# Graph attention with layer norm: the 1/sqrt of the variances as a power on GpSimd, and the check of bounds moved there

## The chip, the cores and the metric

One NeuronCore of a Trainium2 chip runs the whole kernel. The metric is device time in microseconds (us) of one execution. The engines are called PE (TensorE matmul; PEld is its weight load), DVE (VectorE), ACT (ScalarE), POOL (GpSimd) and SP (SyncE, which here issues nearly all DMAs); a name with a q, as SPq or DVEq, is the sequencer that feeds the engine.

## The reference

There are 16 graphs ("batches") of 1024 nodes with 256 features. The reference gives five relations, but the inputs' adjacency is 0 or 1, so only relation 1 can be selected. Cut to what matters:

```python
e_struct = einsum('bid,bjd,rd->bijr', x, x, a_rel)
e_time   = einsum('bijt,rt->bijr', cos(adj[..., None] * time_w), t_rel)
e        = leaky_relu(e_struct + e_time, 0.2)
alpha    = softmax(where(adj selects r, e[..., r], -9e15), axis=-1)
z        = x + einsum('bij,bjd->bid', alpha, x)
out      = (z - mean(z)) / sqrt(var(z) + 1e-5)      # over the 256 features
```

## The kernel before

The work is tiled by 128 rows: 8 tiles in a batch, 128 tiles in all. Every engine runs its own program of steps q; in step q it handles tile q, or a tile some steps ahead or behind. The first 16 tiles and the last 16 are written out; the 96 between are a hardware loop over pairs of batches (16 steps in its body, 6 rounds). There is no scheduler: the order on each engine is the order of the code, and engines wait for each other through semaphores alone.

Scores of a batch are a symmetric matrix; PE computes the upper blocks in `multiply_scores` (12 steps ahead), ACT and DVE make the leaky ReLU of them, and `transpose_scores` (ps_sT) turns blocks to fill the lower ones. DVE adds the mask (`mask_scores`), ACT takes exponentials, ACT and DVE split the probabilities into a high and a low part (pT_hi, pT_lo), and PE multiplies them with the split x in `attend` (ps_o, 24 matmuls of 258 columns). `attend` of a batch's first tile waits until all 8 tiles of that batch's x are split (x_hi, x_lo).

DVE then divides by the row sum and adds x (`invert`, `add_x`, line 651, which gives y and its row sum), and ACT sums the squares (`row_squares`). For a whole batch at a time DVE makes 1/sqrt of the 8 variances by an integer first guess and three Newton steps: eleven small instructions and one for the shift, in `normaliser`, spread over seven places in each of the steps 3 and 4 of the next batch (a step's number here is q modulo 8). In step 4 DVE also runs `check_batch`: six small instructions that test the softmax sums, the peak score and the squares against bounds; at the very end a general path is taken if any was out of bounds. The last batch's eight tiles are normalised in two parts of 6 and 2 tiles by `normaliser_of_last`.

In step 5 DVE takes the greatest score of the next batch (`column_maximum`), PE turns it (`turn_maximum`, L873) ahead of that step's `attend`, and in step 6 DVE reduces it to `neg_max`.

POOL's step q is: `convert` of the adjacency of tile q+4 into bits (L409; it waits for the loads, for the mask's DMA transpose and for ps_sT of tile q), `split_x` of tile q+7 (L415 x_hi, L417 x_lo), and in steps 5, 6 and 7 the normalisation itself, `apply_norm` (L423), three, three and two tiles. SP stores half a batch after POOL's applies, in steps 6 and 7, and behind a store in its queue stand the next adjacency load and the next `turn_mask`, the DMA transpose of the mask.

Of the kernel before, what the change touches and what calls it, by code (L numbers as in the profile page):

```python
# [6 lines left out]
ALU = mybir.AluOpType  # L7
ACT = mybir.ActivationFunctionType
AX_X = mybir.AxisListType.X
# [6 lines left out]
P = 128  # L16
# [25 lines left out]
PLACES = 7  # L42
# [53 lines left out]
def relation_attention(nc: bass.Bass, x: bass.AP, adj: bass.AP, a_rel: bass.AP, t_rel: bass.AP, time_w: bass.AP,  # L96
# [15 lines left out]
    with ExitStack() as ctx:  # L112
# [45 lines left out]
        shift = sb("shift", [P, 2, TILES])  # L158
        newton = sb("newton", [P, TILES])
        good = sb("good", [P, TILES + 1])  # L160
        all_good = sb("all_good", [P, TILES + 1])
# [81 lines left out]
        good_step = sem("good_step")  # L243
        norm_step = sem("norm_step")
        norm_ready = sem("norm_ready")
        applied = sem("applied")
# [66 lines left out]
        def x_target(g, loop):  # L313

            if early(g, loop) and g // 2 % 2 == 1:
                return ps_o[:, 1, :].rearrange("p (k t i) -> p k t i", k=DC, t=2)
            return ps_x

# [77 lines left out]
        def _(pool):  # L396
# [23 lines left out]
            def apply_norm(g, loop, part=0):  # L420
                half, c = g // TILES % 2, g % TILES
                until_all(pool, loop, (norm_ready, g // TILES + 1 + part, 2))
                pool.tensor_scalar(y[:, half, c, :], y[:, half, c, :], rstd[:, half, c:c + 1], shift[:, half, c:c + 1],  # L423
                                   ALU.mult, ALU.add).then_inc(applied, 1)

            def step(q, loop):
# [14 lines left out]
            for c in POOL_APPLIES[1]:  # L441
                apply_norm(ALL - TILES + c, None, part=1)

        @block.scalar
        def _(act):
# [50 lines left out]
            def apply_last(part):  # L496
                act.wait_ge(norm_ready, B + part)
# [54 lines left out]
        def _(dve):  # L552
            def newton_rsqrt(k, result, value, tmp, scale=1.0 / D ** 3):
                if k == 0:
                    return dve.tensor_scalar(value, value, scale, EPS, ALU.mult, ALU.add)
                if k == 1:
                    return dve.tensor_scalar(result.bitcast(I32), value.bitcast(I32), -0.5, RSQRT_MAGIC, ALU.mult, ALU.add)
                if k % 3 == 2:
                    return dve.tensor_tensor(tmp, result, result, ALU.mult)
                if k % 3 == 0:  # L560
                    return dve.scalar_tensor_tensor(out=tmp, in0=tmp, scalar=-0.5, in1=value, op0=ALU.mult, op1=ALU.mult)  # L561
                return dve.scalar_tensor_tensor(out=result, in0=tmp, scalar=1.5, in1=result, op0=ALU.add, op1=ALU.mult)

            def parameters():
                dve.memset(ones[:], 1.0).then_inc(setup_step, 1)
                dve.memset(all_good[:], 1.0).then_inc(setup_step, 1)
# [5 lines left out]
                dve.wait_ge(setup_step, R + 5)  # L572

            def angles():
                count = R + 5
# [65 lines left out]
            def batch_maximum(n, loop):  # L641
                until(dve, max_turned, n + 1, loop, 2)
# [12 lines left out]
            def normaliser(q, place, loop):  # L655

                k = (q % TILES - 3) * PLACES + place
                n = q // TILES - 1
                if not 0 <= k <= NEWTON_OPS or not present(n * TILES, loop) or n == B - 1:
                    return  # L660
                half = n % 2
                sums, var = row_sums[:, half * TILES:(half + 1) * TILES], squared[:, half, :]
                if k == 0:
                    until(dve, squared_ready, (n + 1) * TILES, loop, PAIR)
                else:
                    until(dve, norm_step, n * NEWTON_OPS + k, loop, 2 * NEWTON_OPS)
                if k < NEWTON_OPS:
                    newton_rsqrt(k, rstd[:, half, :], var, newton[:]).then_inc(norm_step, 1)
                else:
                    dve.scalar_tensor_tensor(out=shift[:, half, :], in0=sums, scalar=-1.0 / D, in1=rstd[:, half, :],  # L670
# [280 lines left out]
```

## Time and profile before

| what | us |
|---|---|
| median of 3 runs | 730.81 (727.54 to 731.15) |
| the profiled execution's own time | 728.62 |
| its span in the trace | 726.8 |
| busy: PE, DVE, ACT, POOL | 698.7, 609.0, 529.4, 456.4 |
| mean granted TensorE clock | 0.992 of full speed |

The median is what a comparison uses; the profiled execution is one run, and all times of the trace count from the start of its span. 1.8 us of its time lie outside the span.

### The profile page before, as it was taken

What the parts mean: (1) busy time and instruction counts of PE and PEld (TensorE: products, weight loads), DVE (VectorE), ACT (ScalarE), POOL (GpSimd) and SP (SyncE); (2) the same over time, 40 slices, a digit from 0 to 9 for tenths busy, and PEclk for the clock granted to TensorE, in tenths of its full rate; (3) what the DMA queues carried; (4) which work ended last, traced back from release to release, by engine and by line L of the source; (5) the groups of instructions that cost most, each with busy time, mean ns of one, the idle gap of its engine ahead of it and who ended that gap; (6) DMA issues with size and microseconds to landing.
All of it is one profiled execution on the core that took longest, in us unless ns stands there. A gap on an engine that the chain in (4) does not pass through costs nothing.

```text
span 726.8 us, 18542 instructions
## 1 busy us (share of the span) xinstructions
PE 698.7 (96%) x5416; PEld 667.3 (92%) x5416; DVE 609.0 (84%) x1572; ACT 529.4 (73%) x1018; POOL 456.4 (63%) x514
## 2 busy tenths in 40 slices
PE   7799999999999999999999999999999999999794
PEld 7699999999999999999999999999999999999794
DVE  4787898888879988798887998798897988898674
ACT  5577787777777777777777777776877777777663
POOL 2656567594864768557583666747667385766940
PEclk9999999999999999999999999999999999999998
DMA  5976658487675866659476595756757477585612
GB/s 134 292 224 181 173 179 227 154 225 202 181 205 172 236 189 194 186 164 258 162 220 182 161 257 155 227 184 184 229 159 221 148 224 202 178 215 146 177 41 88
DMA packets 149756, 136.99 MB, mean 188 GB/s; under 512 B 84160, under 2 KB 133312, under 8 KB 149696
## 3 DMA queue, kind: packets, MB, share of 16 engines
q1 hardware_dynamic: 148384, 136.35, 64.2%
q8 instruction: 17, 0.28, 0.2%
q14 instruction: 43, 0.35, 0.1%
q10 hardware_dynamic: 1312, 0.01, 0.1%
HBM read 100.67 MB, written 16.78 MB: 162 GB/s over the span
## 4 chain that ended last, share of the span: by engine, by line
PE 69%; DVE 15%; issue 9%; POOL 3%; ACT 2%; DVEq 1%; DMA 0%; SPq 0%; ACTq 0%; POOLq 0%
PE ps_o L863 37%; PE ps_scores L841 21%; PE ps_sT L826 5%; DVE pT_lo L611 4%; DVE probs L606 3%; PE ps_x L851 3%; PE ps_sT L827 3%; DVE ax_lo L620 2%; DVE newton L561 1%; DVE leaky L633 1%; POOL y L423 1%; DVE y L651 1%; ACT pT_hi L457 1%; POOL x_hi L415 1%; POOL bits L409 1%
## 5 line engine op out<-in xcount | busy, mean ns | idle before, releaser
L863 PE MATMUL ps_o<-x_hi,pT_hi 128*128 128x258 f32 x1024 | 299.1, 292 | 6.9 <-POOL x_lo L417 3.9
L863 PE MATMUL ps_o<-x_hi,pT_lo 128*128 128x258 f32 x1024 | 290.5, 284 | 0.0
L863 PE MATMUL ps_o<-x_lo,pT_hi 128*128 128x258 f32 x1024 | 289.6, 283 | 0.0
L409 POOL TENSOR_SCALAR bits<-adj_rows 128x1024 bf16<-128x1024 int32 x128 | 136.7, 1068 | 187.4 <-PE ps_sT L827 152.5
L492 ACT ACTIVATE leaky<-ps_scores,steep_c 128x256 f32<-128x256 f32 (+2 forms) x192 | 111.7, 584 | 165.1 <-PE ps_scores L841 162.6
L863 PEld LDWEIGHTS ps_o<-x_hi,pT_hi 128*128 128x128 f32 x1024 | 194.4, 190 | 9.3 <-POOL x_lo L417 4.1
L863 PEld LDWEIGHTS ps_o<-x_lo,pT_hi 128*128 128x128 f32 x1024 | 195.0, 190 | 0.6
L863 PEld LDWEIGHTS ps_o<-x_hi,pT_lo 128*128 128x128 f32 x1024 | 194.1, 190 | 0.0
L611 DVE TENSOR_TENSOR pT_lo<-probs,pT_hi 128x1024 fp32r<-128x1024 f32 x128 | 181.9, 1421 | 10.4 <-ACT pT_hi L457 8.3
L457 ACT ACTIVATE pT_hi<-probs 128x1024 fp32r<-128x1024 f32 x128 | 134.6, 1051 | 14.8 <-PE ps_o L863 14.8
L841 PE MATMUL ps_scores<-xT_hi,ax_hi 128*128 128x384 f32 (+2 forms) x384 | 133.2, 347 | 4.6 <-DVE ax_lo L620 4.0
L417 POOL TENSOR_TENSOR x_lo<-x_rows,x_hi 128x256 fp32r<-128x256 f32 x128 | 129.8, 1014 | 10.7
L415 POOL TENSOR_SCALAR x_hi<-x_rows 128x256 fp32r<-128x256 f32 x128 | 106.9, 835 | 43.7 <-PE ps_o L863 30.3
L841 PE MATMUL ps_scores<-xT_hi,ax_lo 128*128 128x384 f32 (+2 forms) x384 | 132.0, 344 | 0.0
L841 PE MATMUL ps_scores<-xT_lo,ax_hi 128*128 128x384 f32 (+2 forms) x384 | 131.9, 344 | 0.0
L606 DVE TENSOR_TENSOR probs<-leaky,maskT 128x1024 f32<-128x1024 f32 (+7 forms) x128 | 109.1, 853 | 19.0 <-DMA maskT<-bits 4.0
L476 ACT ACTIVATE probs<-probs,neg_max 128x1024 f32<-128x1024 f32 (+7 forms) x128 | 98.9, 773 | 3.3 <-DVE probs L606 3.3
L423 POOL TENSOR_SCALAR y<-y,rstd,shift 128x256 f32<-128x256 f32 x123 | 86.6, 714 | 22.2 <-DVE shift L681 11.8
L826 PE MATMUL ps_sT<-ident,leaky 128*128 128x128 f32 x448 | 88.3, 278 | 0.0
L827 PE MATMUL ps_sT<-ident_bits,bits 128*128 128x128 bf16 x448 | 82.3, 219 | 0.0
L841 PEld LDWEIGHTS ps_scores<-xT_hi,ax_hi 128*128 128x128 f32 x384 | 72.5, 189 | 9.6 <-DVE ax_lo L620 5.7
L841 PEld LDWEIGHTS ps_scores<-xT_hi,ax_lo 128*128 128x128 f32 x384 | 72.5, 189 | 5.4
(78 smaller groups left out, 919.7 us busy)
## 6 DMA issues: line engine op xcount, KB each, us to landing
adj_rows<-in_adj_dram SPq DMA_DIRECT2D x128, 512.0 KB, 3.9
x_prep<-in_x_dram SPq DMA_DIRECT2D x64, 256.0 KB, 2.9
x_rows<-in_x_dram SPq DMA_DIRECT2D x64, 256.0 KB, 2.9
out_dram<-y SPq DMA_DIRECT2D x30, 512.0 KB, 3.5
maskT<-bits SPq DMA_TRANSPOSE x128, 2.9
out_dram<-y SPq DMA_DIRECT2D x1, 768.0 KB, 4.1
out_dram<-y SPq DMA_DIRECT2D x1, 256.0 KB, 4.2
a_cols<-in_L_gnn_a_rel_dram ACTq DMA_DIRECT2D x2, 2.5 KB, 3.5
```

The source lines that it names most:

```text
L409: pool.tensor_scalar(bits[:, j % BITS_SLOTS, :], adj_rows[:, j % ADJ_SLOTS, :], -1.0, MASKED, ALU.add, ALU.mult).then_inc(bits_ready, 1)
L415: pool.tensor_scalar(x_hi[:, half, c, 0:D], x_rows[:, g % PAIR, :], 1.0, 1.0, ALU.mult, ALU.mult).then_inc(x_hi_ready, 1)
L417: pool.tensor_tensor(x_lo[:, half, c, 0:D], x_rows[:, g % PAIR, :], x_hi[:, half, c, 0:D].bitcast(F32), ALU.subtract).then_inc(x_lo_ready, 1)
L457: act.activation(pT_hi[:, q % 2, :, :], probs[:, q % 2, :, :], ACT.Copy).then_inc(pT_hi_ready, 1)
L476: act.activation(probs[:, q % 2, c:TILES, :], probs[:, q % 2, c:TILES, :], ACT.Exp, bias=neg_max[:, half:half + 1], scale=1.0).then_inc(pr ...
L492: act.activation(blocks_of_row(half, row, column, count), ps_scores[:, score_bank(n), 0:count * P].rearrange("p (c i) -> p c i", i=P), ACT ...
L606: dve.tensor_tensor(probs[:, q % 2, c:TILES, :], blocks_of_column(half, c), maskT[:, q % MASK_SLOTS, c:TILES, :], ALU.add).then_inc(masked ...
L611: dve.tensor_tensor(pT_lo[:, q % 2, :, :], probs[:, q % 2, :, :], pT_hi[:, q % 2, :, :].bitcast(F32), ALU.subtract).then_inc(pT_lo_ready, 1)
L826: pe.matmul(ps_sT[:, a, :], block_at(half, c, a), ident[:], is_transpose=True, start=True, stop=False)
L827: last = pe.matmul(ps_sT[:, a, :], bits[:, q % BITS_SLOTS, a * P:(a + 1) * P], ident_bits[:], start=False, stop=True)
L841: last = pe.matmul(target, left[:, row, d, :], right[:, half, d, columns], start=(d == 0 and m == 0), stop=(d == DC - 1 and m == 2))
L863: last = pe.matmul(ps_o[:, q % 2, 0:DS], left[:, q % 2, a, :], right[:, half, a, :], start=(a == 0 and m == 0), stop=(a == TILES - 1 and m ...
```

## The change

`normaliser` goes from DVE to POOL and becomes four instructions: scale and add epsilon, a power with exponent -0.5 (a tensor of 8 constants, `minus_half`), multiply with the row sums, scale. `check_batch` goes to POOL too and becomes eight instructions: three that clamp, three that subtract the value from the clamped one, one that squares all differences, one that adds them to `out_of_bounds`. Both stand in POOL's step 4, behind `split_x` and ahead of step 5's `convert`. The last eight tiles keep Newton on DVE, in the two parts as before, with semaphores of their own; their check comes on POOL behind its last apply. DVE's `batch_maximum` in step 6 now waits for the check of two batches before, since that reads the `neg_max` it overwrites. The set-up gets one memset more.

```diff
@@ POOL @@
+            def normaliser(n, loop):
+                half = n % 2
+                until_all(pool, loop, (squared_ready, (n + 1) * TILES, PAIR))
+                pool.tensor_scalar(squared[:, half, :], squared[:, half, :], 1.0 / D ** 3, EPS, ALU.mult, ALU.add).then_inc(norm_step, 1)
+                until_all(pool, loop, (norm_step, 3 * n + 1, 6))
+                pool.tensor_tensor(rstd[:, half, :], squared[:, half, :], minus_half[:], ALU.pow).then_inc(norm_step, 1)
+                until_all(pool, loop, (norm_step, 3 * n + 2, 6))
+                pool.tensor_tensor(shift[:, half, :], row_sums[:, half * TILES:(half + 1) * TILES], rstd[:, half, :], ALU.mult).then_inc(norm_step, 1)
+                until_all(pool, loop, (norm_step, 3 * n + 3, 6))
+                pool.tensor_scalar(shift[:, half, :], shift[:, half, :], -1.0 / D, None, ALU.mult).then_inc(norm_ready, 1)
+            def check_batch(n, loop):
+                until_all(pool, loop, (inv_ready, (n + 1) * TILES, PAIR), (check_step, 8 * n, 16))
+                pool.tensor_scalar(bounded[:, 0:TILES], batch_inv, INV_LOW, INV_HIGH, ALU.max, ALU.min).then_inc(check_step, 1)
+                pool.tensor_scalar(bounded[:, TILES:2 * TILES], sums, SQUARES_LIMIT, None, ALU.min).then_inc(check_step, 1)
+                pool.tensor_scalar(bounded[:, 2 * TILES:], peak, -SCORE_LIMIT, SCORE_LIMIT, ALU.max, ALU.min).then_inc(check_step, 1)
+                until_all(pool, loop, (check_step, 8 * n + 3, 16))
+                pool.tensor_tensor(bounded[:, 0:TILES], bounded[:, 0:TILES], batch_inv, ALU.subtract).then_inc(check_step, 1)
...
+                until_all(pool, loop, (check_step, 8 * n + 7, 16))
+                pool.tensor_tensor(out_of_bounds[:], out_of_bounds[:], bounded[:], ALU.add).then_inc(check_step, 1)
             def step(q, loop):
...
+                if q % TILES == 4 and q // TILES < B and present(q - TILES, loop):
+                    normaliser(q // TILES - 1, loop)
+                if q % TILES == 4 and q // TILES < B and present(q - TILES, loop):
+                    check_batch(q // TILES - 1, loop)
...
+            check_batch(B - 1, None)
@@ DVE @@
             def batch_maximum(n, loop):
+                until(dve, check_step, 8 * (n - 1), loop, 16)
                 until(dve, max_turned, n + 1, loop, 2)
...
             def step(q, loop):
-                normaliser(q, 0, loop)
...
-                if q % TILES == 4 and present(q - 4 - TILES, loop):
-                    check_batch(q // TILES - 1, loop)
-                normaliser(q, 2, loop)
...
             def find_suspects():
-                check_batch(B - 1, None)
-                dve.wait_ge(good_step, 6 * B)
+                dve.wait_ge(check_step, 8 * B)
```

On POOL, in the written-out last pair, the place between step 4's split of x and step 5's bits (batch 14 is at work, batch 13 is normalised) reads so before:

```order
L409 TENSOR_SCALAR bits<-adj_rows 128x1024
L415 TENSOR_SCALAR x_hi<-x_rows 128x256
L417 TENSOR_TENSOR x_lo<-x_rows,x_hi 128x256
L409 TENSOR_SCALAR bits<-adj_rows 128x1024
L415 TENSOR_SCALAR x_hi<-x_rows 128x256
L417 TENSOR_TENSOR x_lo<-x_rows,x_hi 128x256
L423 TENSOR_SCALAR y<-y,rstd,shift 128x256 x3
```

and so in the change, where the numbers of the lines are those of the changed file (L431 is x_lo, L423 is now the bits):

```order
L431 TENSOR_TENSOR x_lo<-x_rows,x_hi 128x256
L446 TENSOR_SCALAR squared<-squared 128x8
L448 TENSOR_TENSOR rstd<-squared,minus_half 128x8
L450 TENSOR_TENSOR shift<-row_sums,rstd 128x8
L452 TENSOR_SCALAR shift<-shift 128x8
L459 TENSOR_SCALAR bounded<-inv 128x8
L460 TENSOR_SCALAR bounded<-squared 128x8
L461 TENSOR_SCALAR bounded<-neg_max 128x1
L463 TENSOR_TENSOR bounded<-bounded,inv 128x8
L464 TENSOR_TENSOR bounded<-bounded,squared 128x8
L467 TENSOR_TENSOR bounded<-bounded 128x17
L423 TENSOR_SCALAR bits<-adj_rows 128x1024
```

Twelve small instructions (L465 and L469 are among them too) now stand between that split and the bits of step 5.

On DVE, step 4 and the head of step 5 of the same stretch read so before, from y of step 4 to the column maximum:

```order
L651 SCALAR_TENSOR_TENSOR y,row_sums<-ps_o,inv,x_rows 128x256
L559 TENSOR_TENSOR newton<-rstd 128x8
L689 TENSOR_SCALAR good<-inv 128x8
L692 SCALAR_TENSOR_TENSOR good<-inv,good 128x8
L698 SCALAR_TENSOR_TENSOR good<-squared,good 128x8
L701 TENSOR_TENSOR all_good<-all_good,good 128x9
L561 SCALAR_TENSOR_TENSOR newton<-newton,squared 128x8
L562 SCALAR_TENSOR_TENSOR rstd<-newton,rstd 128x8
L670 SCALAR_TENSOR_TENSOR shift<-row_sums,rstd 128x8
L633 ISA leaky,maxes<-ps_scores,leaky 128x512
L639 TENSOR_REDUCE column_max<-maxes 128x1
```

In the change all rows from L559 to L670 are gone from there, and the column maximum comes that much earlier in DVE's order.

## Rows read from the trace of the kernel before

**Rows 1.** The page: the chain of work that ended last, shares by engine.
```profile
PE 69%; DVE 15%; issue 9%; POOL 3%; ACT 2%; DVEq 1%; DMA 0%; SPq 0%; ACTq 0%; POOLq 0%
```

**Rows 2.** Waits of PE, 60 to 660 us: total, times, longest.
```profile
PE ps_o L863 <- DVE pT_lo L611: 3.0, 5, 0.7
PE ps_o L873 <- DVE column_max L639: 2.4, 5, 0.5
```

**Rows 3.** PE in order of time (start, duration), around two turned maxima.
```profile
192.44 0.22 PE L827 MATMUL ps_sT<-ident_bits,bits 128*128 128x128 bf16 x1
192.50 0.28 PE L873 MATMUL ps_o<-ident,column_max 128*128 128x128 f32 x1
...
323.39 0.22 PE L827 MATMUL ps_sT<-ident_bits,bits 128*128 128x128 bf16 x1
324.13 0.31 PE L873 MATMUL ps_o<-ident,column_max 128*128 128x128 f32 x1 [0.52 <-DVE column_max L639]
```

**Rows 4.** DVE in order of time, in the batch that ends with 324.13 of rows 3.
```profile
297.45 0.17 DVE L647 RECIPROCAL inv<-ps_o 128x1 f32<-128x1 f32 x1 [3.02 <-PE ps_o L863]
...
317.89 0.16 DVE L559 TENSOR_TENSOR newton<-rstd 128x8 f32<-128x8 f32 x1
...
320.53 0.17 DVE L670 SCALAR_TENSOR_TENSOR shift<-row_sums,rstd 128x8 f32<-128x8 f32 x1
...
323.90 0.16 DVE L639 TENSOR_REDUCE column_max<-maxes 128x1 f32<-128x12 f32 x1
```

**Rows 5.** POOL in order of time, from step 4 of batch 14 on.
```profile
663.25 0.90 POOL L417 TENSOR_TENSOR x_lo<-x_rows,x_hi 128x256 fp32r<-128x256 f32 x1
665.88 1.05 POOL L409 TENSOR_SCALAR bits<-adj_rows 128x1024 bf16<-128x1024 int32 x1 [1.74 <-PE ps_sT L827]
666.89 1.38 POOL L415 TENSOR_SCALAR x_hi<-x_rows 128x256 fp32r<-128x256 f32 x1
...
686.62 0.64 POOL L417 TENSOR_TENSOR x_lo<-x_rows,x_hi 128x256 fp32r<-128x256 f32 x1
```

**Rows 6.** PE and DVE in order of time, same stretch.
```profile
666.55 1.45 DVE L611 TENSOR_TENSOR pT_lo<-probs,pT_hi 128x1024 fp32r<-128x1024 f32 x1
...
687.31 0.58 PE L863 MATMUL ps_o<-x_hi,pT_hi 128*128 128x258 f32 x1 [3.86 <-POOL x_lo L417]
```

**Rows 7.** POOL in order of time, at the start.
```profile
0.26 0.10 POOL L940 MEMSET const-float32-0.0<- 128x1 f32 x1 [0.26 <-issue]
...
1.59 0.30 POOL L402 TENSOR_SCALAR ident_bits<-ident 128x128 bf16<-128x128 f32 x1
...
11.79 0.40 POOL L415 TENSOR_SCALAR x_hi<-x_rows 128x256 fp32r<-128x256 f32 x1
12.28 0.64 POOL L417 TENSOR_TENSOR x_lo<-x_rows,x_hi 128x256 fp32r<-128x256 f32 x1
```

**Rows 8.** POOL in order of time, batch 13, steps 5 to 7 and 0 behind them.
```profile
623.46 1.05 POOL L409 TENSOR_SCALAR bits<-adj_rows 128x1024 bf16<-128x1024 int32 x1 [1.74 <-DMA maskT<-bits]
...
629.25 1.05 POOL L409 TENSOR_SCALAR bits<-adj_rows 128x1024 bf16<-128x1024 int32 x1 [0.87 <-PE ps_sT L827]
...
634.49 1.05 POOL L409 TENSOR_SCALAR bits<-adj_rows 128x1024 bf16<-128x1024 int32 x1 [0.50 <-PE ps_sT L827]
...
641.13 1.48 POOL L417 TENSOR_TENSOR x_lo<-x_rows,x_hi 128x256 fp32r<-128x256 f32 x1
```

**Rows 9.** The chain that ended last: batch 14's first attend (start, us, what).
```profile
648.56 2.96 PE ps_o L863 x24
```

**Rows 10.** The end: POOL and DVE in order of time; SP's last wait (ns, start).
```profile
720.64 0.56 POOL L423 TENSOR_SCALAR y<-y,rstd,shift 128x256 f32<-128x256 f32 x1 [2.58 <-DVE shift L681]
721.65 0.16 DVE L737 TENSOR_REDUCE suspect<-all_good 128x1 f32<-128x9 f32 x1
722.28 0.15 DVE L800 CAST flag<-ps_x 1x1 int32<-1x1 f32 x1 [0.28 <-PE ps_x L925]
L391 SPq EVENT_SEMAPHORE  x1: 3031/3031/3031, 722.5 to 722.5; - x1
```

More of the change, by code:

```diff
@@ L40 @@
 NEWTON_OPS = 2 + 3 * NEWTON_STEPS
-PLACES = 7
 SETS = [
@@ L317, in x_target, with newton_rsqrt @@
             return ps_x
+        def newton_rsqrt(engine, k, result, value, tmp, scale=1.0 / D ** 3):
+            if k == 0:
+                return engine.tensor_scalar(value, value, scale, EPS, ALU.mult, ALU.add)
+            if k == 1:
+                return engine.tensor_scalar(result.bitcast(I32), value.bitcast(I32), -0.5, RSQRT_MAGIC, ALU.mult, ALU.add)
+            if k % 3 == 2:
+                return engine.tensor_tensor(tmp, result, result, ALU.mult)
+            if k % 3 == 0:
+                return engine.scalar_tensor_tensor(out=tmp, in0=tmp, scalar=-0.5, in1=value, op0=ALU.mult, op1=ALU.mult)
+            return engine.scalar_tensor_tensor(out=result, in0=tmp, scalar=1.5, in1=result, op0=ALU.add, op1=ALU.mult)
         def present(index, loop):
@@ L421, in apply_norm @@
                 half, c = g // TILES % 2, g % TILES
-                until_all(pool, loop, (norm_ready, g // TILES + 1 + part, 2))
+                if loop is None and g >= ALL - TILES:
+                    pool.wait_ge(last_norm_ready, 1 + part)
+                else:
+                    until_all(pool, loop, (norm_ready, g // TILES + 1, 2))
                 pool.tensor_scalar(y[:, half, c, :], y[:, half, c, :], rstd[:, half, c:c + 1], shift[:, half, c:c + 1],
                                    ALU.mult, ALU.add).then_inc(applied, 1)
+            def normaliser(n, loop):
[8 more added lines that the diff above has]
+                pool.tensor_scalar(shift[:, half, :], shift[:, half, :], -1.0 / D, None, ALU.mult).then_inc(norm_ready, 1)
@@ L496, in apply_last @@
             def apply_last(part):
-                act.wait_ge(norm_ready, B + part)
+                act.wait_ge(last_norm_ready, 1 + part)
                 for c in ACT_APPLIES[part]:
@@ L552, in _ @@
         def _(dve):
[L553 to L562, printed above, removed]
             def parameters():
                 dve.memset(ones[:], 1.0).then_inc(setup_step, 1)
-                dve.memset(all_good[:], 1.0).then_inc(setup_step, 1)
+                dve.memset(out_of_bounds[:], 0.0).then_inc(setup_step, 1)
+                dve.memset(minus_half[:], -0.5).then_inc(setup_step, 1)
                 for r in range(R):
@@ L653, in add_x @@
                                          accum_out=row_sums[:, q % PAIR:q % PAIR + 1]).then_inc(y_ready, 1)
[L655 to L670, printed above, removed]
-                                             op0=ALU.mult, op1=ALU.mult).then_inc(norm_ready, 1)
             def normaliser_of_last(part):
@@ L705, in step @@
                     invert(q - 2, loop)
-                normaliser(q, 0, loop)
                 if present(q - 2, loop):
                     add_x(q - 2, loop)
-                normaliser(q, 1, loop)
                 if q % TILES == 5 and present(q + 3, loop):
@@ L726, in step @@
                     leaky_scores(q - 1 + SCORES, loop)
-                normaliser(q, 5, loop)
                 if present(q, loop):
                     lower_pT(q, loop)
-                normaliser(q, 6, loop)
                 if present(q + 2, loop):
```

51 lines of the change are left out of this document (21 added, 30 removed).

## The prediction

> **What bounds the kernel now.** I began with the chain that ended last: PE holds 69% of it and DVE 15% [rows 1], so a gain must be a stretch in which PE stands still. Next I read what PE waited for between 60 and 660 us. In 600 us there are only two entries, five waits each, all on DVE: pT_lo for 3.0 us together and the column maximum for 2.4 us [rows 2]. So there the normaliser and the check cost nothing on DVE unless they stand before one of these ten waits.
>
> Half of them do. In a batch without a wait the turned maximum starts 0.06 us after the last ps_sT matmul has started; at 323.39 it starts 0.74 us after [rows 3]: 0.68 us lost. The cause is to be seen on DVE: it stood 3.02 us at the head of that batch, where the loop goes round, and then runs without a wait to 324 us; inside that run, from 317.89 to 320.70, it does nothing but Newton, check and shift, and the column maximum comes at 323.90 [rows 4]. The other five waits, on pT_lo, come within the first steps behind the turn of the loop, before any normaliser, and the change does not reach them.
>
> Then I looked for PE's longest stop behind 60 us, short of the last tile. It is at 687.31, and it is on POOL: 3.86 us for x_lo [rows 6]. In the last tiles PE has no more scores to compute, its steps get short, and POOL becomes the bound. POOL waits for ps_sT before its bits at 665.88 and then shows no further wait until the x_lo that ends at 687.26 [rows 5]. Whatever POOL does more between these marks, PE waits longer.
>
> **The change, part by part.**
>
> *Removed from DVE, a gain.* The stretch 317.89 to 320.70 alone is 2.8 us [rows 4], four times the 0.68 us by which the column maximum is late; removing it makes the wait go, and the rest of the 2.8 us buys nothing, as PE is next behind. With five such waits that is between 2.4 us (the idle time as listed, [rows 2]) and 3.4 us (five times 0.68). I take 3.0. In the other batches PE does not wait for DVE, and the saving is hidden behind PE's matmuls.
>
> *Added on POOL, the small instructions.* Twelve per batch, in step 4. The trace has no POOL arithmetic on 8 columns. From below it has a memset of one column, 0.10 us; from above a tensor_scalar on 128 columns, 0.30, and a tensor_tensor on 256, 0.64 [rows 7]. The tensor_scalar of 256 columns takes 0.40, so 128 columns are worth 0.10, and by that line 8 columns cost 0.2. I take 0.2 for each of the eleven that are not the power: 2.2 us. A dependent one starts 0.08 us after the one before has ended (x_hi at 11.79, 0.40 long, then x_lo at 12.28 [rows 7]), with six such joints: 0.5 us.
>
> *The power.* No row has one. Below: another 0.2, as any small instruction. Above: eleven dependent small instructions at 0.28, what the Newton form would cost on POOL, 3.1 us. One instruction on 8 columns is nearer to a tensor_tensor than to eleven, and I take 1.0. Together POOL's step 4 grows by 3.7 us; the ends are 1.7 (all at 0.1, joints as before) and 6.9 (0.3 each, power 3.1).
>
> A rule of the Trainium skill speaks against this part: "GPSIMD Engine Reference", section 4.1, puts elementwise work on VectorE and calls GpSimd about twice as slow for instructions with two inputs. By it, twice DVE's 0.17 us [rows 4] for all twelve, the group would be 4.6 us with the joints and the sum 0.9 us higher; no row here shows such an instruction on POOL.
>
> *Where that growth lies, in the middle.* POOL's step 4 ends in a wait anyway. In batch 13 it stands 1.74 us before step 5's bits, 0.87 before step 6's and 0.50 before step 7's [rows 8], 3.1 us, and the x_lo that closes the batch ends at 642.61, 5.95 us before the attend that needs it starts at 648.56 [rows 8, 9]. So 3.7 us cost nothing here; the cover is 9.0 us and beyond it every batch pays. SP's queue is hidden too: its stores wait for POOL's applies of steps 6 and 7, and by step 7 the delay has shrunk to 3.7 - 3.1 = 0.6 us. Likewise step 6's new wait of `batch_maximum`, with the turn of DVE's later work queued behind it: POOL has two steps' time to finish the check.
>
> *The same growth at the end.* In batch 14, the split of step 4 ends at 664.15 and the bits start at 665.88; of the new 3.7 us, 1.74 fall into that wait [rows 5]. The remaining 2.0 us, called X below, go down the chain to PE's 687.31 with nothing to absorb them: the stop of 3.86 becomes 5.9 us. By the ends above, X is 0.0 to 5.2 us. Batch 14's own normalisation then follows without later bits or splits behind it and is off the path.
>
> *At the very end.* Part two of the last batch stays as it was. Its check now starts after POOL's apply at 721.20 and takes eight instructions and three joints, 1.8 us, so the flag's chain starts at about 723.1 instead of 721.65, and the flag is ready at 723.9 instead of 722.43. SP's last wait, which also covers the stores, lasts until 725.5 [rows 10]: 1.6 us to spare, cost nothing; if the check took over 3.4 us, the excess would be paid. The memset added to the set-up is one small instruction on DVE; nothing for it in the sum.
>
> **Sum.** 728.62 - 3.0 + 2.0 = 727.6 us for the profiled execution. That execution lies 2.2 us below the median of the three runs, 730.81; I halve the difference and predict 728.7. About 0.5%, 3.6 us, is what a measurement of this kernel can tell from no change, so this is no change.
>
> **The rivals.**
>
> *The small instructions are nearly free and DVE's relief reaches further.* At 0.1 us each, with a power of 0.2, X is about 0.1, and with the upper 3.4 us of gain the time is 725.3. If the lighter DVE also took the five waits on pT_lo with it (3.0 us, [rows 2]), it is 722.3; from a seventh of them on it is below 725.0 and counts as faster. For it: pT_lo is late only where DVE has fallen behind. Against it: those waits precede the removed work. Chance 0.22.
>
> *The power is dear.* If it runs element by element in a program of POOL, nothing in the trace limits it to 3.1 us. The time is slower by 3.6 us when X reaches 6.6, that is step 4 at 8.4 and the power at 5.7 us. From 6.3 us on the cover of 9.0 in the middle is gone too, and each further microsecond is paid in some twelve batches: at 10 us, 3.7 us in each and 11 at the end, about 780 us. Against it: only 8 columns. Chance 0.16, slower.
>
> *DVE's large instructions hold POOL up.* x_hi takes 0.40 us at 11.79 but 1.38 at 666.89, while DVE's pT_lo with two SBUF inputs runs from 666.55 to 668.00 [rows 5 to 7]; so a small instruction that falls there pays up to 1 us. If three joints of the new chain meet one, X is 5.0 and the time 728.62 - 3.0 + 5.0 = 730.6. Against it: large DVE instructions that now find small ones in their way would have held up x_hi or y there instead, so most of it is a change of victim. Here belongs also that the column maximum stays late for another reason (+2.0, 730.6). Chance 0.12, no change.
> "GPSIMD Engine Reference", section 1, has the mechanism: the SBUF interface is shared, with contention when DVE reads two SBUF inputs; the trace agrees with it by that 1.38 against 0.40.
>
> My forecast, small gain against small loss, has 0.50. That makes faster 0.22, within 0.5% 0.62 (0.50 + 0.12), slower 0.16. Range: down to 724.5, the upper part of the first rival; up to 734, the power at about 6.5 us (X 7.5: 733.1, and the 1.1 that I put on for the median). Alone, the forecast reaches from X 0.0 to 5.2: 726.7 to 731.9, with the 1.1.
>
> **What the profile after would show.** The five waits for the column maximum gone, and those for pT_lo still there. A group of twelve small instructions on POOL between x_lo and the bits of step 4, about 3.7 us long, of which the power is 1.0. The stop of PE for x_lo near 687 us some 2 us longer, 3.86 to 5.9. The flag later by some 1.5 us, and SP's last wait still ending on the stores. The prediction is wrong if the power takes over 5.7 us, if POOL's chain in front of the last batch gets shorter rather than longer, or if DVE's turn of the loop, the 3.02 us, changes with its program.

## The result and the profile after

The changed kernel takes 721.53 us (median of 4 runs, 721.21 to 721.85) against 730.6 for the kernel before in the same comparison: a ratio of 0.9884, 95% interval 0.9857 to 0.9912. That is 1.2% faster, and below the range that was given. The profiled execution took 721.21 us with a span of 719.1, against 728.62 and 726.8.

First the chain that ended last, shares by engine, of the kernel after. PE's share was 69% [rows 1]:

```profile
PE 92%; POOL 3%; DVE 2%; issue 1%; ACT 1%; DMA 0%; SPq 0%; POOLq 0%; DVEq 0%
```

What PE waited for from 60 us to the end (total, times, longest). Of the ten waits on DVE [rows 2] none is left, those on pT_lo included:

```profile
PE ps_x L919 <- DVE suspect L733: 7.2, 1, 7.2
PE ps_o L857 <- POOL x_lo L431: 5.2, 1, 5.2
```

PE in order of time (start, duration): one ps_sT row and three turned maxima of the kernel after. The maximum follows the matmul by 0.05 us, where it was 0.74 [rows 3], and the maxima of these three batches are 42.81 us apart:

```profile
276.93 0.28 PE L867 MATMUL ps_o<-ident,column_max 128*128 128x128 f32 x1
...
319.69 0.22 PE L821 MATMUL ps_sT<-ident_bits,bits 128*128 128x128 bf16 x1
319.74 0.28 PE L867 MATMUL ps_o<-ident,column_max 128*128 128x128 f32 x1
...
362.55 0.28 PE L867 MATMUL ps_o<-ident,column_max 128*128 128x128 f32 x1
```

Two rows of the kernel before stand between the maxima of [rows 3]. From 192.50 to 236.83 are 44.33 us, to 279.76 another 42.93, to 324.13 again 44.37:

```profile
236.83 0.31 PE L873 MATMUL ps_o<-ident,column_max 128*128 128x128 f32 x1 [0.29 <-DVE column_max L639]
...
279.76 0.28 PE L873 MATMUL ps_o<-ident,column_max 128*128 128x128 f32 x1
```

So two batches, one turn of the loop, took 87.26 us and now take 85.62, and the half behind the loop's turn was long by 1.52 to 1.56, the other by 0.12. Between the second turned maximum (that of the second batch) and the last the trace is 605.51 us before and 597.21 after, 8.30 less. The granted TensorE clock is 1.00 from 64 to 660 us in both, so none of this is the clock. Ahead of that stretch it is 64.07 and 62.88. That is not the change: before, the granted clock was at 0.50, its 1.2 GHz level, from 35.3 to 38.7 us, and over all kernels below, of either program, the stretch is 63.49 to 64.99 with such a fall and 62.67 to 63.24 without (the two with 64 waits at the start and the one with 111 left out). Behind it are 57.22 and 59.01: 1.8 more.

What is gone is on DVE. In order of time, the last instruction of a turn of the loop and the first of the next, in the kernel after:

```profile
290.11 1.23 DVE L646 TENSOR_TENSOR probs<-leaky,maskT 128x896 f32<-128x896 f32 x1
291.27 0.15 DVE L688 RECIPROCAL inv<-ps_o 128x1 f32<-128x1 f32 x1
```

Before, 3.02 us of idle stood ahead of that reciprocal [rows 4]. Its row puts them down to PE's ps_o, but the attend named there, which ended at 297.31, is that of the next tile. The attend that the reciprocal needs had ended 4.7 us ahead of it, with this row of PE:

```profile
292.48 0.28 PE L863 MATMUL ps_o<-x_hi,pT_lo 128*128 128x258 f32 x1
```

The register instruction that opens DVE's turn came 4.04 to 4.20 us behind the branch that closes the one before, at each of the five turns; after, 0.25 to 0.28. I call this the standstill. PE, ACT, POOL and SP have no more than 0.3 us there in either kernel. The queue that brings instructions (packets, MB, share), first before, then after:

```profile
q14 instruction: 43, 0.35, 0.1%
```

```profile
q14 instruction: 17, 0.14, 0.1%
```

In the kernel before five of these packets of 8 KB fall into each turn of the loop, in the kernel after none. So the first reading was that DVE's loop is fetched anew at each turn, and that the change ended this.

On POOL the twelve small instructions stand where they were expected. Step 4 of batch 14 in the kernel after:

```profile
654.61 0.20 POOL L446 TENSOR_SCALAR squared<-squared 128x8 f32<-128x8 f32 x1
654.90 1.67 POOL L448 TENSOR_TENSOR rstd<-squared,minus_half 128x8 f32<-128x8 f32 x1
656.65 0.21 POOL L450 TENSOR_TENSOR shift<-row_sums,rstd 128x8 f32<-128x8 f32 x1
656.94 0.25 POOL L452 TENSOR_SCALAR shift<-shift 128x8 f32<-128x8 f32 x1
657.27 1.14 POOL L459 TENSOR_SCALAR bounded<-inv 128x8 f32<-128x8 f32 x1
658.49 0.45 POOL L460 TENSOR_SCALAR bounded<-squared 128x8 f32<-128x8 f32 x1
...
660.24 0.22 POOL L469 TENSOR_TENSOR out_of_bounds<-out_of_bounds,bounded 128x17 f32<-128x17 f32 x1
660.42 2.03 POOL L423 TENSOR_SCALAR bits<-adj_rows 128x1024 bf16<-128x1024 int32 x1
```

They take 5.85 us, of which the power is 1.67, and the wait of 1.74 in front of the bits [rows 5] is gone. PE's stop for x_lo, 3.86 before [rows 6]:

```profile
679.19 0.58 PE L857 MATMUL ps_o<-x_hi,pT_hi 128*128 128x258 f32 x1 [5.15 <-POOL x_lo L431]
```

So 1.3 of the 1.8 us behind the last maximum is this stop. Behind it the granted clock was at 0.50 in both kernels, from 687.3 to 690.7 before and from 678.5 to 685.2 after; the kernel before with its loop placed elsewhere (below) has the longer of the two as well, so that is not shown to be the change's.

The end of the kernel after, POOL, DVE and SP's last wait, against [rows 10]:

```profile
713.74 0.56 POOL L440 TENSOR_SCALAR y<-y,rstd,shift 128x256 f32<-128x256 f32 x1 [2.59 <-DVE shift L704]
716.27 0.22 POOL L469 TENSOR_TENSOR out_of_bounds<-out_of_bounds,bounded 128x17 f32<-128x17 f32 x1
716.53 0.17 DVE L731 TENSOR_REDUCE suspect<-out_of_bounds 128x1 f32<-128x17 f32 x1 [2.89 <-POOL out_of_bounds L469]
717.17 0.15 DVE L794 CAST flag<-ps_x 1x1 int32<-1x1 f32 x1 [0.28 <-PE ps_x L919]
```

```profile
L405 SPq EVENT_SEMAPHORE  x1: 429/429/429, 717.3 to 717.3; - x1
```

DVE's suspect started 1.01 us behind the start of POOL's last y before (720.64 to 721.65) and 2.79 behind it after (713.74 to 716.53); SP waits on for 0.43 us, where it was 3.03.

### The profile page after: what moved, and what is told of

It is laid out like the page before. It is cut to its first block, busy times and chain, and to the rows that moved or that the text cites. A ratio compares the mean times of both kernels' runs of the same rounds, so it can differ in the third digit from the quotient of the medians.

```text
span 719.1 us, 18444 instructions
## 1 busy us (share of the span) xinstructions
PE 695.0 (97%) x5416; PEld 665.9 (93%) x5416; DVE 562.0 (78%) x1297; ACT 529.0 (74%) x1018; POOL 566.9 (79%) x702
## 4 chain that ended last, share of the span: by engine, by line
PE 92%; POOL 3%; DVE 2%; issue 1%; ACT 1%; DMA 0%; SPq 0%; POOLq 0%; DVEq 0%
PE ps_o L857 50%; PE ps_scores L835 28%; PE ps_sT L820 7%; PE ps_x L845 4%; PE ps_sT L821 3%; POOL y L440 1%; POOL bits L423 1%; DVE ax_lo L660 1%; DMA t_cols<-in_L_gnn_t_rel_dram 0%; DVE xT_lo L657 0%; ACT ax_hi L515 0%; PE ps_o L867 0%; ACT leaky L542 0%; ACT xT_hi L513 0%; POOL x_hi L429 0%
## 5 line engine op out<-in xcount | busy, mean ns | idle before, releaser
L423 POOL TENSOR_SCALAR bits<-adj_rows 128x1024 bf16<-128x1024 int32 x128 | 140.4, 1097 | 92.5 <-PE ps_sT L821 74.9
L651 DVE TENSOR_TENSOR pT_lo<-probs,pT_hi 128x1024 fp32r<-128x1024 f32 x128 | 174.9, 1366 | 18.8 <-ACT pT_hi L507 11.1
L431 POOL TENSOR_TENSOR x_lo<-x_rows,x_hi 128x256 fp32r<-128x256 f32 x128 | 128.8, 1006 | 10.7
L440 POOL TENSOR_SCALAR y<-y,rstd,shift 128x256 f32<-128x256 f32 x123 | 121.0, 992 | 12.2 <-DVE shift L704 12.2
L429 POOL TENSOR_SCALAR x_hi<-x_rows 128x256 fp32r<-128x256 f32 x128 | 100.3, 783 | 15.2 <-DMA x_rows<-in_x_dram 13.0
```

Of the source, the lines that this page charges most:

```text
L423: pool.tensor_scalar(bits[:, j % BITS_SLOTS, :], adj_rows[:, j % ADJ_SLOTS, :], -1.0, MASKED, ALU.add, ALU.mult).then_inc(bits_ready, 1)
L429: pool.tensor_scalar(x_hi[:, half, c, 0:D], x_rows[:, g % PAIR, :], 1.0, 1.0, ALU.mult, ALU.mult).then_inc(x_hi_ready, 1)
L431: pool.tensor_tensor(x_lo[:, half, c, 0:D], x_rows[:, g % PAIR, :], x_hi[:, half, c, 0:D].bitcast(F32), ALU.subtract).then_inc(x_lo_ready, 1)
L651: dve.tensor_tensor(pT_lo[:, q % 2, :, :], probs[:, q % 2, :, :], pT_hi[:, q % 2, :, :].bitcast(F32), ALU.subtract).then_inc(pT_lo_ready, 1)
```

## The experiments

The theories, in the order in which they fell or stood. A: the length of DVE's turn decides, 355 instructions are fetched again and 290 are not (counted in the trace, with waits, register and branch instructions; "records" in the expectations). B: it is the work, Newton and check ahead of the column maximum and pT_lo. C: both together. P: the place of the loop in DVE's program decides. Ratios are to the kernel before, with 95% intervals.

**Longer again, without work.** Empty waits in DVE's loop make its turn longer by 65 instructions, and by 47 in a second kernel (there 5 and 6 stand for 8 and 9; an instruction holds up to two of these waits):

```diff
                 if present(q + 2, loop):
                     mask_scores(q + 2, loop)
+                if loop is not None:
+                    for _ in range(8 if q else 9):
+                        dve.wait_ge(ident_ready, 1)
```

> The changed kernel with 65 empty waits on VectorE per turn of its loop (on a semaphore that has been set since the start), so that its turn has 355 records again, as in the kernel before, and not 290. No computation differs. Theory A (the length of VectorE's turn: 355 records are fetched again at every turn, and VectorE stands still for 4 us there): the gap behind VectorE's branch is 4 us again at each of the five turns, the instruction queue moves some 40 packets, the turned maxima alternate between 44.4 and 42.9 us, and the time is 5 to 8.5 us above the changed kernel's, 726.5 to 730. Theory B (the small Newton and check instructions in front of the column maximum and of pT_lo made PE wait): empty waits keep VectorE's arithmetic as short as the change made it, so the gap does not matter and the time stays at 721.5, within 1 us.

> The changed kernel with 47 empty waits per turn of VectorE: 337 records, between the 290 of the changed kernel and the 355 of the kernel before. Theory A: the time goes with the gap: either no gap and 721.5, within 1 us, or the full gap and 726.5 to 730 as with 65 waits, with nothing in between if there is a limit, or in between (2 us or so of gap, 724 to 726) if the fetch costs by its length. Theory B: 721.5, within 1 us.

721.3 us, 0.9903 (0.9879 to 0.9928), and 720.85, 0.9892 (0.9861 to 0.9922). The standstill and its packets are back in both, 2.7 to 3.1 us:

```profile
292.23 1.23 DVE L646 TENSOR_TENSOR probs<-leaky,maskT 128x896 f32<-128x896 f32 x1
295.81 0.17 DVE L688 RECIPROCAL inv<-ps_o 128x1 f32<-128x1 f32 x1 [2.34 <-issue]
```

but PE waits for nothing and the maxima stay 42.81 us apart. Theory A, as a price, fell: a standstill of 2.8 us costs nothing.

**The work of before, with fewer instructions.** The empty wait that `until_all` puts first is left out in `mask_scores` and `add_x` (339 instructions per turn):

```diff
-            engine.wait_ge(ident_ready, 1)
+            if first:
+                engine.wait_ge(ident_ready, 1)
```

> The kernel before, with Newton and the check on VectorE as they were, but without the empty wait that stands ahead of each mask_scores and add_x in the loop: 339 records per turn of VectorE, not 355, and the same arithmetic in the same order. Theory A: whatever the length does, the gap behind the branch and the time go together; if the limit lies between 339 and 355 the gap falls under 0.5 us and the time by 5 to 8.5 us, to 722 to 726; if it lies below 339 the gap stays at 4 us and the time at 730. Theory B (VectorE's small instructions cost PE the waits): 730, within 1 us, and a gap that is gone would not alter it.

726.94 us, 0.9983 (0.9968 to 0.9998), standstill 4.10 to 4.29: nearly nothing changes, and it told little.

**One part alone: the power on POOL, the check on DVE.** All calls of `normaliser` on DVE go; the check goes to the end of DVE's step 7 and waits for POOL's normaliser.

```diff
-                normaliser(q, 0, loop)
...
+                if q % TILES == 7 and present(q - 7 - TILES, loop):
+                    check_batch(q // TILES - 1, loop)
```

> One part of the change alone: the power on GpSimd replaces Newton, the check of the bounds stays on VectorE (at the end of the eighth step of a batch, where it waits for the normaliser). VectorE's turn has 310 records. Theory A: 310 is near enough to 290 that the gap is gone (under 0.5 us) and the whole gain in the loop is there: 721 to 724, the end a little shorter on GpSimd since the eight check instructions (2 to 3 us of stalls and work before PE's stop on x_lo) are not there. If the limit lies below 310, the gap stays and the time is 728 to 731. Theory B: the column maximum's five waits (2.4 us each) were due to Newton and the check together, so a part of them stays: 725 to 728, whatever the gap.

718.58 us, 0.988 (0.9846 to 0.9914); no standstill, no wait of PE in the loop. PE's stop on x_lo is 3.1 us, not the 5.15 of the changed kernel: without the check's eight instructions POOL's growth does not reach it.

**Work without length, and work with length.** Seven idle reductions per batch on DVE at Newton's places (DVE is then busy for 605.8 us; 609.0 before, 562.0 after), without and with 49 instructions of empty waits:

```diff
+                    dve.tensor_reduce(idle_out[:, k, :], ident[:].unsqueeze(1).to_broadcast([P, 3, P]), AX_X, ALU.max).then_inc(idle_step, 1)
```

> The changed kernel with seven extra reductions of 128x384 to 128x3 on VectorE per batch, whose results nobody reads, at the places where Newton stood: about as much work per batch as Newton and the check took there (3.1 us), in a short turn of 305 records. Theory B (VectorE's work in front of the column maximum makes PE wait): PE's waits on column_max are back, 0.5 us or more at each of the batches, and the time is 724 to 729. Theory C (both together: the standstill at the turn costs PE time only where Newton and the check have eaten the lead that VectorE has; work without a standstill costs nothing): no gap behind the branch, marks 42.81 us apart, 721.5 within 1.5 us.

> The same seven reductions per batch and 49 empty waits per turn: 354 records, as long a turn and as much work on VectorE as in the kernel before. Theory C: the standstill is back and now reaches PE, as in the kernel before: waits of PE on pT_lo or column_max once per turn of the loop, marks that alternate between 43.5 to 44.4 and 42.9, and a time of 725 to 730. Theory B: the same time as with the seven reductions alone. If the standstill is 2.8 us as with the empty waits alone and VectorE's lead still covers it, the time stays at 721.5 to 723, and theory C holds only for the longer standstill of 4.1 us.

722.09 us, 0.9908 (0.9889 to 0.9926), and 721.8, 0.991 (0.9894 to 0.9927). The first has no standstill, the second one of 2.7 us; in neither does PE wait in the loop. Theory B fell with the first. The second leaves C only for a longer standstill.

**Newton on DVE without the check, and Newton on DVE with the check on POOL.** The first of the two also leaves out the empty waits of the lean kernel. The second has the check behind the applies of a batch's sixth step. The cut shows the first:

```diff
-                if q % TILES == 4 and present(q - 4 - TILES, loop):
+                if q % TILES == 4 and present(q - 4 - TILES, loop) and loop is None:
                     check_batch(q // TILES - 1, loop)
```

> The kernel before with Newton on VectorE, without the empty waits ahead of mask_scores and add_x and without the check of the bounds inside the loop (it stays for batches 0 and 13 to 15, so batches 1 to 12 go unchecked): 319 records per turn of VectorE. Theory C: the limit lies between the 310 records that showed no gap and the 337 that did. If 319 is under it, the gap is gone, the marks are 42.81 us apart and the time is 719 to 722 although Newton's eleven instructions still stand on VectorE. If 319 is over it, the gap is there, and with the check gone the waits of PE shrink but stay: 722 to 727. Theory B: Newton alone keeps about two thirds of the waits, 724 to 728, whatever the gap.

> The other part of the change alone: the check of the bounds on GpSimd, in the sixth step of a batch behind the applies, Newton stays on VectorE: 335 records per turn. Theory C: 335 is over the limit (337 was), so the gap behind the branch stays, 2.8 to 4.1 us; Newton eats a part of VectorE's lead, so PE still waits at each turn: 724 to 729. Theory A alone (length decides, work does not) would give the same gap and the full 730. Theory B: the check is a third of the small instructions, so a third of the gain: 727 to 729.

724.96 us, 0.9948 (0.9931 to 0.9964), and 724.66, 0.9947 (0.9931 to 0.9964). Waits of PE from 60 to 660 us, of the one and of the other:

```profile
PE ps_o L865 <- DVE pT_lo L612: 4.4, 5, 1.1
```

```profile
PE ps_o L862 <- DVE pT_lo L631: 2.6, 5, 0.5
```

The first has only 319 instructions per turn and a standstill of 4.19 to 4.65 us, longer than the 2.7 of turns with 354. So length doesn't order them. These two give the price: standstills of 3.61 to 3.77 us made a turn of the loop 0.82 to 0.87 longer than 85.62, those of 4.19 to 4.65 made it 1.0 to 1.4 longer, and up to 3.1 us were free. From the first group of turns I estimate DVE's lead at 2.8 us, from the second at 3.2; what passes it is paid by PE about one for one, at pT_lo (in the second, 0.46 us more of standstill made a turn 0.43 longer). The column maximum is late only where a long standstill, Newton and check come together on DVE (before, and the runs with its full program and a standstill); it is on time in these two.

**The place alone.** Empty waits ahead of the loop, in the first microseconds; the loop itself is untouched. Three kernels from the one before (+16, +64, +111 instructions), one from the changed one (+64); again two waits make one instruction:

```diff
             def angles():
+                for _ in range(128):
+                    dve.wait_ge(setup_step, R + 5)
                 dve.wait_ge(params_loaded, 16 * 2)
```

> The kernel before with 16 records of empty waits ahead of VectorE's loop, in the first microseconds, where VectorE waits 3.86 us for the time parameters; the loop itself is the same, 355 records, but starts at record 286 and not 270. So far the standstill at the turn went with the start of the loop: 2.8 us at 253 and 260, 3.65 at 264, 4.1 to 4.6 at 270. Theory P (the place of the loop in VectorE's program decides how long the standstill is): it is not 4.1 us here; if it rises on with the place, 4.5 to 5.5 us, and the time 732 to 737, since each us beyond about 3 costs PE one us per turn. Theory Q (what stands in the loop decides): 4.1 us, and 729 to 730.

> The same with 64 records, so that the loop starts at record 334. Theory P: a standstill other than 4.1 us, between 1 and 6 us, and the time follows: no more than 723 under 3 us, 734 or more over 5 us. Theory Q: 4.1 us and 729 to 730.

> The same with 111 records, so that the loop starts at record 381, which is 128 behind the 253 of the changed kernel; a fetch of instructions moves 8 KB, and four or five of them at each turn serve 355 records, so a unit of 128 records is likely. Theory P: 2.8 us of standstill as at 253, covered by VectorE's lead: marks 42.81 us apart, or with only the small wait for the column maximum, and 722 to 725, with all of Newton and the check still on VectorE. Theory Q: 4.1 us and 729 to 730. (Up to 1.5 us of it may be lost at the start, where the empty waits no longer fit in VectorE's wait.)

> The changed kernel with 64 records of empty waits at the same place: VectorE's loop has its 290 records but starts at record 317 and not 253. Theory L (the length of the turn decides whether it is fetched again; the limit lies between 310 and 319): no gap at the turn and 721.5, within 1 us. Theory E (where the loop starts and ends decides; loops that ended up to record 569 showed no gap, those from 589 on did): it ends at 607 and the gap is there, 2 to 5 us, the instruction queue moves some 40 packets; the time is 721.5 to 728, by how far the gap passes 3 us.

727.43 us, 0.9985 (0.9972 to 0.9998); 724.31, 0.9928 (0.991 to 0.9947); 736.34, 1.0096 (1.0078 to 1.0114); 744.29, 1.0213 (1.0182 to 1.0243). The second is the kernel before with all its work on DVE and 355 instructions per turn, and it has no standstill:

```profile
296.32 1.32 DVE L608 TENSOR_TENSOR probs<-leaky,maskT 128x896 f32<-128x896 f32 x1
297.56 0.15 DVE L649 RECIPROCAL inv<-ps_o 128x1 f32<-128x1 f32 x1
```

```profile
q14 instruction: 19, 0.16, 0.1%
```

No wait of PE in the loop, and maxima 42.81 us apart throughout; its time is still 4.9 us long at the start, where the 64 instructions of waits hold DVE's first phase instruction until 8.05 us (5.08 before) and the second maximum comes at 68.94. The 111 of the third cost 9.5 us there (73.55), more than the 7.6 by which it is slower than the kernel before. The fourth is the changed kernel with its short turn of 290, and it stands still twice at each turn, at the branch and again behind the reciprocal:

```profile
299.23 1.23 DVE L648 TENSOR_TENSOR probs<-leaky,maskT 128x896 f32<-128x896 f32 x1
302.25 0.17 DVE L690 RECIPROCAL inv<-ps_o 128x1 f32<-128x1 f32 x1 [1.78 <-issue]
306.04 0.48 DVE L694 SCALAR_TENSOR_TENSOR y<-ps_o,inv,x_rows 128x256 f32<-128x256 f32 x1 [3.63 <-issue]
```

```profile
PE ps_o L859 <- DVE pT_lo L653: 13.8, 5, 2.8
```

With that the length alone (theory L) fell too, and no theory had expected the second stop. One of the fourth kernel's five turns lost some 2.7 us more than the others, and there the granted clock was at 0.50 from 573.5 to 580.2, behind PE's wait for pT_lo; that much of its time is not the standstill alone. Theory P as first put, 2.8 us again at 381, was wrong (4.03 to 4.65), and at 286 it was 4.06 to 4.32, as at 270. Laid side by side, the first and last instruction of the loop in DVE's program say what decides:

| kernel | first, last | per turn | standstill, us |
|---|---|---|---|
| after | 253, 542 | 290 | none |
| power alone | 259, 568 | 310 | none |
| after, busy | 260, 564 | 305 | none |
| before +64 | 334, 688 | 355 | none |
| after, 47 and 65 waits | 253, 589 and 607 | 337, 355 | 2.71 to 3.12 |
| after, busy, 49 waits | 260, 613 | 354 | 2.70 to 2.77 |
| check alone | 264, 598 | 335 | 3.61 to 3.77 |
| before, lean; without check | 270, 608; 588 | 339; 319 | 4.10 to 4.65 |
| before | 270, 624 | 355 | 4.04 to 4.20 |
| before +16 | 286, 640 | 355 | 4.06 to 4.32 |
| after +64 | 317, 606 | 290 | 2.70 to 3.00, and a second |
| before +111 | 381, 735 | 355 | 4.03 to 4.65 |

Cut the program into units of 128 instructions with a border anywhere from 190 to 204 (and 318 to 332, 446 to 460 and so on): every loop without a standstill lies in three units, every other touches four. Before, 270 to 624 is in four; after, 253 to 542 is in three. The rows do not fix the unit at 128: every length from 119 to 135 has a border that fits them.

"Runtime: NRT & Kernel Launch" of the Trainium skill, section "Instruction fetch mechanics", has the principle: instructions are streamed in order, and a branch to a place outside the present window makes the engine wait for a fetch. The trace agrees, with 2.7 to 4.65 us per turn. The page gives a window of two blocks of 256 instructions; no border makes the rows above fit that, and the packets here are of 8 KB, 43 in 0.35 MB, so the measured units decide for DVE here.

**The rule put to kernels that had not run.** The kernel before with the 64 spread, four in each of the 16 steps ahead of the loop (334 to 688, the place of +64 again), and the changed kernel with 112 so spread (365 to 654, three units, although both numbers lie behind those of the changed kernel's +64), with 14 in place of the 8:

```diff
+                if loop is None and q < 2:
+                    for _ in range(8):
+                        dve.wait_ge(ident_ready, 1)
```

> The kernel before with four records of empty waits in each of VectorE's 16 steps ahead of the loop, so that the loop starts at record 334 as with the 64 at the start, but in places where VectorE waits anyway. Theory P (place): no gap at the turn, marks 42.81 us apart, and the 4.9 us lost at the start with the 64 in one place are mostly back: 718.5 to 721.5, that is, no slower than the changed kernel; the change's own worth would then be nothing or a loss of up to 2 us. Rival (the change itself relieves VectorE): slower than the changed kernel by more than 1 us even without the standstill, 723 to 726.

> The changed kernel with seven records of empty waits in each of the 16 steps ahead of VectorE's loop, 112 in all: the loop starts at record 365 and ends at 655. Theory P with units of 128 records and borders near 194, 322, 450: it lies within three units (322 to 706), so there is no gap at the turn and none of the stops that 64 records brought (744 us): 721.5 to 724, with up to 2 us lost ahead of the loop. Rival (the further back the loop starts or ends, the worse): 607 was over the limit, so 655 is too, gap 2.7 us or more and 726 to 746.

720.62 us, 0.9882 (0.9865 to 0.99), and 721.04, 0.9893 (0.9878 to 0.9909), on the same chip. Neither has a standstill, and a turn takes 85.62 us in both. So the kernel before is as fast as the changed one once its loop lies in three units: its span is 719.1 us, the same figure as the changed kernel's, though not in each part (below).

**The stop that is left.** PE's stop on x_lo is taken away by splitting x earlier in the last batch, in the kernel before so placed and in the one with the power alone:

```diff
+EARLY = {114: (121, 122), 115: (123, 124), 116: (125,), 117: (126,), 118: (127,), 119: (), 120: ()}
...
-                if present(q + SPLIT, loop):
-                    split_x(q + SPLIT, loop)
+                for g in (EARLY.get(q, (q + SPLIT,)) if loop is None else (q + SPLIT,)):
+                    if present(g, loop):
+                        split_x(g, loop)
```

> The kernel before, placed as in the run above, with the split of x for the last batch earlier: two tiles each in GpSimd's steps 114 and 115, one in 116 to 118, none in 119 and 120. PE's stop of 3.9 us on x_lo ahead of the last batch goes, and the slower PE behind it (7 tiles whose matmuls took 5.5 and 2.94 us): 713 to 717. If GpSimd's later applies or the mask's bits become the next bound, 716 to 720.

> The power on GpSimd, the check on VectorE (the faster of the two parts alone, loop at record 259, no gap), with the same earlier split of x. PE's stop of 3.08 us on x_lo goes: 713.5 to 717, about the same as the kernel before placed and split. If they differ by more than 1 us the power or Newton is worth something of its own, as the last batch's end shows it.

715.29 us, 0.9822 (0.9809 to 0.9835), the fastest of all, and 717.55, 0.9849 (0.9835 to 0.9862), a little above what was expected. Neither waits for x_lo any more. The first gains 5.3 us on the same kernel without the earlier split (720.62), where the stop was 3.9; there the granted clock was also at 0.50 from 678.5 to 685.2, behind the stop, and here it is 1.00 from 660 to 690. What PE waits for on DVE from 60 us on, besides the flag's chain, in the first and in the second:

```profile
PE ps_o L868 <- DVE pT_lo L613: 0.8, 2, 0.4
```

```profile
PE ps_o L863 <- DVE pT_lo L633: 2.7, 2, 2.4
```

In the second the stop moved rather than went: DVE's check, at the end of a step since it must wait for POOL's normaliser, stands ahead of a pT_lo that PE now needs at once.

## Why the prediction was wrong

The step that failed is the sentence on the waits for pT_lo, that they come "before any normaliser, and the change does not reach them", with the term that rested on it, a gain of 3.0 us. The loop gave 8.30. The waits were due to DVE's standstill, which the prediction saw as 3.02 us "where the loop goes round" and took as given: its last sentence names a change of these 3.02 us as a sign of being wrong, but no chance and no term stood for it. The row names PE as the releaser [rows 4], and the attend that DVE needed had ended long before. By shortening DVE's program the change moved the loop from four units to three, and the standstill went with all ten waits. What would have shown this is the instruction queue: 43 packets, five per turn, for a loop that only goes round.

Point by point:

- The five column-maximum waits are gone, as predicted, but the stretch of Newton and check was only half their cause: with the loop in three units the same stretch costs nothing (before +64, before placed).
- The term was too small also because idle time was counted: 5.4 us are listed for the ten waits [rows 2], and the maxima lost 8.3. Laid matmul by matmul beside the kernel after, the batch that ends at 324.13 lost 0.77 at a pT_lo wait listed as 0.58 and 0.67 at the maximum's, listed as 0.52, and some 0.1 more behind each: 1.64 in all, five times a run. So the loss is better read from one turned maximum to another.
- Small instructions on POOL at 0.2 us were right: 0.19 to 0.27 where nothing held them up (a two-input one of 128x8 took 0.20; 0.17 on DVE [rows 4]). The joints at 0.08 were right. The power at 1.0 was low: 1.67, and 1.71 as a mean of 15. Two others were held up, to 1.14 and 0.45, as the third rival had it, so the group took 5.85 us and not 3.7, and mostly 6.40 in the batches of the middle.
- X, 2.0 us at PE's stop, came out at 1.3 (3.86 to 5.15), and at 1.9 to 2.0 in six kernels with the same POOL program (stops of 5.74 to 5.85). That it is so near is luck, as two errors cancel. By the prediction's own rule a group of 5.85 gives 5.85 - 1.74 = 4.1, and POOL was indeed 4.0 us behind at the next split. But "nothing to absorb them" was wrong: 2.7 of it came back in the last step, where POOL's two applies and x_hi had stood beside DVE's large instructions and now fell into a wait of DVE. First before, then after:

```profile
681.36 2.83 POOL L423 TENSOR_SCALAR y<-y,rstd,shift 128x256 f32<-128x256 f32 x2
685.18 1.36 POOL L415 TENSOR_SCALAR x_hi<-x_rows 128x256 fp32r<-128x256 f32 x1
```

```profile
675.93 1.10 POOL L440 TENSOR_SCALAR y<-y,rstd,shift 128x256 f32<-128x256 f32 x2
678.01 0.41 POOL L429 TENSOR_SCALAR x_hi<-x_rows 128x256 fp32r<-128x256 f32 x1
678.79 1.16 DVE L646 TENSOR_TENSOR probs<-leaky,maskT 128x768 f32<-128x768 f32 x1 [4.94 <-DMA maskT<-bits]
```

- That the growth is hidden in the middle was right: with 6.40 us there, the maxima are 42.81 apart.
- The check at the end took 2.1 us (714.38 to 716.49) and not 1.8. No cost is to be seen, but SP's spare time shrank from 3.0 to 0.43 us.
- The first rival was on the right side, with pT_lo in it, but for another reason: that a lighter DVE takes the waits along. The busy kernel has DVE's old load and no wait.

The net of the change itself, both kernels in three units, is nothing that the time can tell: 720.62 against 721.04 us on one chip, in runs that spread over 2.6 and 3.0 us. The traces of these two show a loss at the end all the same: PE's stop on x_lo is 3.86 and 5.80, and behind the last maximum stand 57.6 and 59.7 us. (The changed kernel itself has the span of the first, 719.1, because it is 1.4 shorter ahead of the second maximum, where its clock did not fall, and 1.4 longer behind the last.)

What stays open is why a standstill is 2.7 us in some loops and 4.1 or more in others; the first packet behind the branch starts 0.9 to 1.2 us after it in the former and 2.2 or later in the latter (1.5 to 1.8 where the standstill is 3.6 to 3.8), the turn goes on 1.7 to 2.2 us behind that packet in all of them, and neither the length nor the place in the unit orders them. That the engine keeps four units and fetches one ahead of the one it is in, so that a loop of three stays, would fit the rows of the table, but no run tests it by itself and it is not shown.

## What to carry to other kernels

In a kernel with a hardware loop, read the gap behind each engine's branch and the instruction queue's packets first: a loop that fetches in every turn can lose more than the work that one means to move, and any edit of that engine's program, ahead of the loop too, can switch this on or off. Before a gain is put down to the work that was moved, run the old kernel with empty instructions ahead of the loop, so that both lie alike. A wait of one engine is worth looking for where the lead of another is eaten, not only where its instructions stand.

## What was not expected of the hardware

- DVE's loop ran without fetching when its instructions lay in three units of 128, and stood still for 2.7 to 4.65 us per turn when they touched four; 64 empty instructions ahead of the loop ended it in one kernel and brought it to another, whose stretch between the second and the last turned maximum went from 597.2 to 614.7 us (some 2.7 of it in a turn with a stretch at the lower clock).
- A power on GpSimd takes 1.67 us for 128x8, eight times a multiplication of that size (0.21).
